# Two selective-scan mixers: decays and spread C rows in PSUM, the product by B on GpSimd

## The diff under test

Each decay tile goes to one of two PSUM banks (psD), and each scan and each exponential waits for its own tile. GpSimd makes the product by B, into one of five slots of h. The row of C is spread over the partitions by two TensorE products of a selection matrix with the high and the low part of x_dbl, into one PSUM bank (psC); only B is still loaded by DMA. Everything that prepares the next batch and turns the output of the last goes through a single PSUM bank (psA), item by item, counted by two semaphores; its places among the states are new. Silu takes one pass over four tiles after four passes that add the bias; the softplus takes whole batches, not halves; delta and du have two copies. The loops over batches are unrolled. The wait for x moves from the start stage to the first mixer's statistics.

```diff
-        delta = st.sb("delta", [P, ET, L])
-        delta_next = st.sb("delta_next", [P, ET, L])
-        du = st.sb("du", [P, ET, L])
+        delta = st.sb("delta", [P, 2, ET, L])
+        du = st.sb("du", [P, 2, ET, L])
...
-        decay = st.sb("decay", [P, 2, ET, L])
-        h = st.sb("h", [P, 4, ET, L])
-        bc = st.sb("bc", [P, 4, 2, L])
+        h = st.sb("h", [P, SLOTS, ET, L])
+        b_rows = st.sb("b_rows", [P, 4, L])
...
-        psA = st.ps("psA", [P, 4, L])
+        psD = st.ps("psD", [P, 2, L])
+        psC = st.ps("psC", [P, L])
+        psA = st.ps("psA", [P, L])
...
+            @block.gpsimd
+            def _(pool):
+                for b in range(B):
+                    if b == 0:
+                        pool.wait_ge(item_read, dbl(0) + 2)
+                        low_part(pool, c_low[:, 0, :], x_dbl[:], c_high[:, 0, :]).then_inc(c_split, 1)
+                    for n in range(NS):
+                        s = b * NS + n
+                        pool.wait_ge(b_in[n % 4], (b * 4 + n // 4) * 16 + 17)
+                        if s >= SLOTS:
+                            pool.wait_ge(summed, s - SLOTS + 2)
+                        for r in range(2):
+                            if n == 0:
+                                pool.wait_ge(du_ready, 2 * b + r + 2)
+                            ets = slice(r * 2, r * 2 + 2)
+                            pool.tensor_tensor(h[:, s % SLOTS, ets, :], du[:, b % 2, ets, :],
+                                               b_rows[:, n % 4, :].unsqueeze(1).broadcast_to([P, 2, L]), ALU.mult).then_inc(driven, 1)
...
+                def spread_c(b, n):
+
+                    if n == 0:
+                        pe.wait_ge(c_split, b + 2)
+                    pe.matmul(psC[:], pick[:, n, :], c_high[:, b % 2, :], start=True, stop=False)
+                    pe.matmul(psC[:], pick[:, n, :], c_low[:, b % 2, :], start=False, stop=True).then_inc(c_made, 1)
...
+                    for m in range(NS):
+                        s = b * NS + m
+                        pe.wait_ge(weighted, s + 2)
+                        if s + 1 < STEPS:
+                            spread_c((s + 1) // NS, (s + 1) % NS)
+                        if m < 2 and b:
+                            turn_output(b - 1, 2 * m)
+                        if m == 0:
+                            skip_path(b)
+                            if b:
+                                turn_output(b - 1, 1)
+                        if more:
+                            if m == 2:
+                                pe.wait_ge(ctx_in, 16 * b + 33)
+                            if m in (2, 3):
+                                project(b + 1, 2 * m - 4)
+                            elif 4 <= m < 8:
+                                convolve(b + 1, m - 4)
+                            elif m == 8:
+                                project_steps(b + 1)
+                            elif m in (9, 10):
+                                widen_steps(b + 1, 2 * m - 18)
+                        add_up(b, m, (0, 1))
+                        if m == 1 and b:
+                            turn_output(b - 1, 3)
+                        if more:
+                            if m in (2, 3):
+                                project(b + 1, 2 * m - 3)
+                            elif m in (9, 10):
+                                widen_steps(b + 1, 2 * m - 17)
+                        add_up(b, m, (2, 3))
...
+                def silu(b):
+                    act.wait_ge(item_read, convolved(b, ET - 1) + 2)
+                    act.activation(flat(u[:]), flat(u[:]), ACT.Silu).then_inc(u_ready, 1)
...
+                def decays(b, n, ets):
                     for et in ets:
...
+                        k = (b * NS + n) * ET + et
+                        if k >= 2:
+                            act.wait_ge(scanned, k)
+                        act.activation(psD[:, k % 2, :], delta[:, b % 2, et, :], ACT.Exp, scale=A[:, et, n:n + 1]).then_inc(decayed, 1)
...
+                        decays(b, n, (0,))
+                        if more:
+                            if n in (5, 6):
+                                pad(b + 1, 2 * n - 9)
+                            if n in (12, 13):
+                                widened_parts(b + 1, 2 * n - 23)
+                        decays(b, n, (1,))
+                        if more:
+                            if n == 11:
+                                copy_steps(b + 1)
+                            if n in (12, 13):
+                                exponential(b + 1, n - 12)
+                        decays(b, n, (2, 3))
+                        if more:
+                            if n in (4, 5):
+                                pad(b + 1, 2 * n - 8)
+                            if 6 <= n < 10:
+                                biased(b + 1, n - 6)
+                            if n == 9:
+                                silu(b + 1)
+                            if n in (11, 12):
+                                widened_parts(b + 1, 2 * n - 22)
+                            if n == 14:
+                                logarithm(b + 1)
+                        if n == 7:
+                            gates(b)
...
+                def scan(b, n, ets):
+                    s = b * NS + n
+                    for et in ets:
+                        dve.wait_ge(driven, 2 * s + et // 2 + 2)
+                        dve.wait_ge(decayed, s * ET + et + 2)
+                        row = h[:, s % SLOTS, et, :]
+                        dve.tensor_tensor_scan(row, psD[:, et % 2, :], row, 0.0, ALU.mult, ALU.add).then_inc(scanned, 1)
+
+                def weigh(s):
+                    dve.wait_ge(scanned, (s + 1) * ET + 1)
+                    dve.wait_ge(c_made, s + 2)
+                    dve.tensor_tensor(h[:, s % SLOTS, :, :], h[:, s % SLOTS, :, :], psC[:].unsqueeze(1).broadcast_to([P, ET, L]),
+                                      ALU.mult).then_inc(weighted, 1)
...
+                if x_in is not None:
+                    dve.wait_ge(x_in, 16)
...
+                for b in range(B):
+                    for n in range(NS):
+                        s = b * NS + n
+                        scan(b, n, (0, 1))
+                        if b and n in (2, 3):
+                            add_output(b - 1, 2 * n - 4)
+                        scan(b, n, (2, 3))
+                        if b and n in (2, 3):
+                            add_output(b - 1, 2 * n - 3)
+                        if b and n == 1:
+                            gate_output(b - 1)
+                        if s:
+                            weigh(s - 1)
+                        if b < B - 1 and n == 13:
+                            one_plus(b + 1)
+                        if b < B - 1 and n == 14:
+                            softplus(b + 1)
```

## The program it belongs to

```python
x_dbl = einsum('ke,bel->bkl', x_proj_w, u)           # u = silu(conv(in_proj(ctx)) + conv_b)
dt_lo, Bm, Cm = x_dbl[:, :DR], x_dbl[:, DR:DR + DS], x_dbl[:, DR + DS:]
delta = softplus(einsum('er,brl->bel', dt_proj_w, dt_lo) + dt_proj_b)
def step(state, xs):
    d_t, B_t, C_t, u_t = xs
    dA = exp(d_t[..., None] * A)                     # A = -exp(A_log), 16 states
    state = state * dA + (d_t * u_t)[..., None] * B_t[:, None, :]
    return state, einsum('ben,bn->be', state, C_t)
y = (scan of step) + D * u
x = x + swapaxes(y * silu(z))                        # z is the layer norm of x
```

## Baseline

| what | value |
|---|---|
| median of 3 runs | 5436.73 us (5435.25 to 5438.68) |
| profiled execution | 5441.19 us, span 5439.5 us |
| busy: PE, DVE, ACT, POOL | 4096.9, 3522.5, 1816.6, 1357.6 us |
| 78.9 to 400 us (mixer 0), 321.10 us: PE, DVE, ACT, POOL busy | 207.28, 318.87, 139.67, 0.00 us |
| the same stretch: granted clock of TensorE | 0.85 |
| 1760 to 2380 us (mixer 2), 620.00 us: PE, DVE, ACT, POOL busy | 402.26, 613.99, 239.79, 0.00 us |

### Its profile

How to read it: one execution, slowest core, us unless ns; L and a number is a source line. 1 busy time by engine, 2 the same in 40 slices (tenths; PEclk the granted TensorE clock), 3 DMA queues, 4 the chain that set the end, 5 groups by cost and what they waited for, 6 DMA issues and landing times. The chain is left out here.

```text
span 5439.5 us, 51245 instructions
## 1 busy us (share of the span) xinstructions
PE 4096.9 (75%) x15867; PEld 2826.4 (52%) x15867; DVE 3522.5 (65%) x4529; ACT 1816.6 (33%) x3149; POOL 1357.6 (25%) x1383
## 2 busy tenths in 40 slices
PE   5666554999965667567888764088896899999798
PEld 2222243777732222245666633044475788888577
DVE  6999963555555999965675635122286677777632
ACT  3444312444402444322111121011264455555422
POOL 0000014121231000002222203611263666666200
PEclk8888756999987888768989886599998999999899
DMA  2111103555532111100101000099885222222100
GB/s 79 58 56 57 52 34 101 189 189 184 183 122 66 61 56 54 51 16 35 46 12 45 15 18 33 9 288 288 279 314 193 65 78 79 78 78 72 58 1 31
DMA packets 208731, 505.56 MB, mean 93 GB/s; under 512 B 33577, under 2 KB 35433, under 8 KB 203056
## 3 DMA queue, kind: packets, MB, share of 16 engines
q1 hardware_dynamic: 168496, 390.97, 22.1%
q0 software_dynamic: 40064, 112.46, 6.8%
HBM read 401.66 MB, written 101.68 MB: 93 GB/s over the span
## 5 line engine op out<-in xcount | busy, mean ns | idle before, releaser
L609 PE MATMUL m_psY<-m_h,ident 128*128 128x512 f32 x1024 | 588.3, 729 | 407.6 <-DVE m_h L755 407.4
L609 PEld LDWEIGHTS m_psY<-m_h,ident 128*128 128x128 f32 x1024 | 229.4, 234 | 764.1 <-DVE m_h L755 500.2
L773 DVE TENSOR_TENSOR_SCAN m_h<-m_decay,m_h 128x512 f32<-128x512 f32 x512 | 584.3, 1204 | 2.7 <-ACT m_decay L690 2.5
L690 ACT ACTIVATE m_decay<-m_delta,m_A 128x512 f32<-128x512 f32 x512 | 326.7, 710 | 538.1 <-DVE m_h L773 537.9
L755 DVE TENSOR_TENSOR m_h<-m_h,m_bc 128x2048 f32<-128x2048 f32 x128 | 292.5, 2285 | 0.1
L766 DVE TENSOR_TENSOR m_h<-m_du,m_bc 128x2048 f32<-128x2048 f32 x128 | 290.9, 2272 | 1.1 <-DVE m_du L760 1.0
L912 POOL DMA_INDIRECT e_xg<-z_rows,e_idx x128 | 127.5, 996 | 483.9 <-PE e_psT L939 419.2
L431 POOL DMA_INDIRECT slot_token<-n_tok_i,n_slot_i x192 | 188.2, 980 | 208.0 <-DVE n_tok L399 131.0
L1933 PE MATMUL e_psG<-e_z_high,e_wa_high 128*128 128x512 f32 x448 | 181.2, 404 | 66.2 <-POOL e_wa_low L1940 66.2
L2472 DVE TENSOR_REDUCE a_top<-a_psS 128x1 f32<-128x512 f32 x256 | 175.7, 687 | 80.6 <-PE a_psS L1935 80.6
L2406 ACT ACTIVATE a_pT_high<-a_psT 128x512 fp32r<-128x512 f32 x256 | 152.1, 594 | 218.1 <-PE a_psT L2311 218.1
(11 more groups left out here) (402 smaller groups left out, 10710.8 us busy)
## 6 DMA issues: line engine op xcount, KB each, us to landing
m_bc<-m_bc_rows SPq DMA_DIRECT2D x128, 512.0 KB, 3.6
e_wa<-in_L_ffn_w SPq DMA_DIRECT2D x32, 1024.0 KB, 6.0
slot_rows<-e_out SPq DMA_DIRECT2D x32, 1024.0 KB, 4.2
e_wa<-in_L_ffn_w_gate SPq DMA_DIRECT2D x64, 384.0 KB, 5.9
e_wa<-in_L_ffn_w_up SPq DMA_DIRECT2D x64, 384.0 KB, 7.2
e_wb<-in_L_ffn_w_down SPq DMA_DIRECT2D x64, 384.0 KB, 11.2
e_wb<-in_L_ffn_w SPq DMA_DIRECT2D x32, 512.0 KB, 6.2
slot_rows<-e_out SPq DMA_DIRECT2D x64, 256.0 KB, 10.7
```

The costliest lines, as they stand in the source:

```text
L609: last = pe.matmul(psY[:, et, :], g.ident[:], h[:, n % 4, et, :], start=False, stop=(n == NS - 1), skip_group_check=True)
L690: last = act.activation(decay[:, n % 2, et, :], delta[:, et, :], ACT.Exp, scale=A[:, et, n:n + 1])
L773: last = dve.tensor_tensor_scan(h[:, j, et, :], decay[:, n % 2, et, :], h[:, j, et, :], 0.0, ALU.mult, ALU.add)
```

## Forecast, written ahead of the run

VectorE was taken to set the mixers' pace: 128 x (8.87 - 6.9) = 252 us saved, less 48 for ScalarE's detours, less about 20 for TensorE's convolving states, plus about 10, is 194 net: 5242 us, range 5195 to 5325.

## On the chip

Change in run time: -3.0%.

The kernel after takes 5269.14 us (median of 4 runs, 5264.0 to 5274.67) against 5435.99 us for the one before (median of 4, 5420.87 to 5438.68). The ratio is 0.9699 with a 95% interval of 0.9678 to 0.972, so 167 us less. The profiled execution after took 5271.51 us, its span is 5269.6 us.

A forecast was written before the change was run, and what follows sets the result against it.

The forecast's parts named there:

- GpSimd stays hidden: In the mixers, GpSimd's four products by B take 5.8 us per state, below the 6.68 us left on VectorE.
- way to a slower kernel: In the mixers, GpSimd's products stretch beside VectorE to 3.4 us per 128x512: 13.6 us per state, about 6040 us; slower 0.05.
- Handover of decays: In each mixer state, scan and exponential wait for each other's bank: 0.1 to 0.3 us, so 6.9 us per state.
- ScalarE's detours: Silu, gates and logarithm between decays bring table loads of 1.28 us out and back: about 6 us per batch, 48 in all.
- the convolving states: In four states of a batch, TensorE also convolves and goes past the pace, costing about 20 us in all.
- The opening: Overlapped load of x and fewer table loads in the opening softplus save about 10 us.

## Looking back

### Why the prediction was right, and which terms were off

The forecast was 5242 us, 194 us less than before; it came out 167 us less. The direction and the mechanism held, and large terms were off in opposite directions, so that it came this near is in part luck.

**Main cause.** VectorE set the pace of the mixers with 8.87 us per state, back to back. The change takes the product by B from it, and a state takes 6.66 us: 128 x (8.87 - 6.66) = 283 us. With this product put back on VectorE and the rest left as changed, the kernel took 5514 us, 245 more, and 1.5% more than the kernel before. So the whole gain is this move. What surrounds it costs time by itself, and one part of it, the operands in PSUM, is what makes the move pay.

**GpSimd stays hidden: right, for a reason the forecast did not give.** It judged GpSimd by its time alone, at 5.8 us per state; the halves took 2.35 us each, 4.7 per state. What matters more is where VectorE's operands lie. With only the product moved to GpSimd and decays, B and C left in SBUF, the kernel took 5713 us: GpSimd's median half rose to 3.25 us and single scans to 3.4 from 1.2. In the kernel after, only the 8 of 256 halves that begin beside a product of two SBUF inputs on VectorE are stretched, to 3.18 us. The rule that the Trainium skill gives in "SBUF — State Buffer", section "Who interferes with whom", is that a VectorE instruction with two SBUF inputs contends with a GpSimd one that reads SBUF, and that one with at most one SBUF input does not, outside VectorE's two-port modes; both traces agree (scans at most 3.375 us in the first case, 1.225 in the second). The forecast's way to a slower kernel, 3.4 us for one 128x512 product on GpSimd, fits this contention: in the trace before, that product started at 2706.09 us, inside a VectorE product of two SBUF inputs that ran from 2705.26 to 2708.34. Its condition was missed: the change puts decays and C into PSUM, so it does not arise between the scans and products by C and GpSimd. Its price, about 6040 us, was too high for the one run that met the condition (5713 us, with 3.25 us for twice as large a product).

**Handover of decays, 0.22 us per state: it measured nothing.** The forecast added this for scan and exponential handing a bank to each other. Four scans in a row take 4.48 us from start to start with two PSUM banks as with two SBUF buffers: ScalarE makes one exponential of 0.69 us in each 1.12 us of scan and stands idle for the 0.42 us between. So the forecast was about 28 us too slow here.

**ScalarE's detours, 48 us, and the convolving states, 20 us: mis-sized, 93 us together.** This is the step that failed. A detour is what ScalarE does between two decays: a table load, the gates or the silu, a table load back. The forecast priced table loads and ScalarE's own work, and put late convolutions on TensorE's account. It was right that a convolving state goes past the pace (7.73 us on TensorE, from 121.53 to 129.26 and to 136.99, against 6.66). But VectorE does not wait for TensorE there: its only waits for C, 1.8 us, come at the ends of the mixers. The lateness stands in ScalarE's queue, which is worked through in order: ScalarE waits 3.29 us for a convolution, then goes on its detour, and only then makes the next decay. With one tap in place of four in the later batches, the waits for decays fell from 93.1 to 49.5 us and the kernel took 5232 us; without Silu's table loads they fell to 42.8 us and it took 5240 us. Each fall is about half, but the two overlap: both runs are also rid of some 11 us that TensorE's low clock cost in the kernel after (two waits at the silu of 7.1 us in place of 3.8, and one wait of 4.49 us in mixer 0, in a stretch from 452 to 472 us at a granted clock of 0.51).

**TensorE's other work: not foreseen, about 20 us.** The additions to x wait 13.3 us in both mixers. The output is turned item by item through the single bank, and the second item stands in TensorE's queue behind another sum, that of D and u (231.77 to 237.42 us in the first batch, at a granted clock of 0.61); before, all four items were turned at once. The gating waits 11.9 us for the last sums, where it was 8.0. With these, C's 1.8 and GpSimd's few, VectorE's idle time in the mixers grew by 113.5 us, where the forecast had set aside 68. Its work fell by 275.5 us, where the forecast had 252. So the mixers gained 275.5 - 113.5 = 162 us. No run took the shares of this paragraph apart.

**The opening, 10 us: nearly nothing.** The forecast expected this from the load of x that now overlaps with the first mixer and from fewer table loads in the softplus. The overlapped load of x brings mixer 0's first scan from 82.41 to 80.60 us, although the first columns of weights are used 4.4 us earlier (17.24 against 21.68). In mixer 2, from its first instruction on VectorE to its first scan, 68.96 us pass, 66.03 before. What was saved is lost ahead of the step sizes. Silu is now one pass over four tiles; TensorE stands idle 4.09 us for it and then needs 6.30 us for the next projection, at a granted clock of 0.57, where it was 3.63 at 1.00. So the first step size comes at 55.09 us, in place of 52.08. The softplus over the whole batch did save, as forecast: from there to du 20.9 us pass, in place of 24.5. So the two openings together give back 1 us more than they win; the rest of the 8 us by which the spans differ outside the mixers lies in other stages and was not traced to the change.

### What to carry to other kernels

In these runs work moved from VectorE to GpSimd was free while VectorE read at most one operand of each instruction from SBUF, and cost more than it freed where both lay there; look at the spread of both engines' durations, not at the mean of one. When buffering is cut from states to tiles, go through the in-order queue of the engine that fills the buffer: every wait in it, for whichever engine, now stands before the next tile, and a detour and a late input add up. Price a queue by its waits and not by its busy time.

### What the runs showed of the hardware

A scan reads its decays from PSUM at the same cost as from SBUF (1202 against 1204 ns).

TensorE's clock made the wait at the silu longer in the first batch of each mixer. TensorE's timeline after, in the first batch and then in the second, and the window table of the same stretches (us, then busy us and count of PE, PEld, DVE, ACT, POOL, then the granted clock, DMA share, GB/s):

```profile
147.49 0.79 PE L650 MATMUL m_psC<-m_c_high,m_pick 48*128 48x512 f32 x1 [2.71 <-DVE m_h L866]
...
148.64 6.50 PE L621 MATMUL m_psA<-m_xpad,m_diag 128*128 128x512 f32 x8
...
291.95 0.50 PE L650 MATMUL m_psC<-m_c_high,m_pick 48*128 48x512 f32 x1 [2.71 <-DVE m_h L866]
...
292.61 3.70 PE L621 MATMUL m_psA<-m_xpad,m_diag 128*128 128x512 f32 x8
```

```profile
140.69:147.49 6.80, 4.09 (x10) 1.52 (x8) 6.79 (x6) 3.77 (x6) 3.74 (x3) 1.00 0.11 40
148.60:155.20 6.60, 6.60 (x10) 2.90 (x10) 5.49 (x4) 1.41 (x3) 0.99 (x1) 0.57 0.11 40
292.60:296.30 3.70, 3.70 (x10) 1.77 (x10) 3.70 (x5) 1.38 (x2) 1.46 (x1) 1.00 0.16 54
```

In both batches the stall at the gates left TensorE idle for 2.71 us, waiting for VectorE. In the first the granted clock, 1.00 (2.4 GHz) until 147.49, was 0.57 in the stretch after, most of it at 1.2 GHz, and the convolution took 6.50 us; ScalarE stood 4.76 us in front of it, and VectorE waited 7.10 us at the silu. In the second the clock stayed at 1.00, the convolution took 3.70 us, ScalarE stood 1.48 us and VectorE 3.82. So the low clock cost 3.3 us of the wait. The same idle time went before a fall of the clock in the first batches of the two mixers and before none in the other four; what decides it, these runs do not show.
